# A vision transformer tower on eight cores: low parts moved to other places and engines, TensorE fillers spread, activation tables loaded by one-element calls, the gate's exponential on GpSimd

## The chip, the cores and the metric

The kernel runs on the 8 cores of one Trainium2 chip, one image on each core and no exchange between them. The time is device microseconds of the slowest core. TensorE is PE in the rows, VectorE is DVE, ScalarE is ACT, GpSimd is POOL and SyncE, which issues the transfers, is SP. TensorE runs at one of two granted clocks, 2.4 GHz (1.00 in the rows) and 1.2 GHz (0.50).

## The reference

A core embeds its 128x128 image into 64 patches, sets two class tokens ahead, and so holds S = 66 tokens of D = 192 values. An attention with complex scores follows, called the encoder below, then four layers of which layers 1 and 3 also have eight experts:

```python
scores = jnp.sqrt(sr * sr + si * si)              # encoder, 12 heads of 16
h = h + softmax(scores) @ v                       # on layernorm(h); a second layernorm follows
for i in range(4):
    nx = t5_layer_norm(h, ln1[i])                 # root mean square over 192
    h = h + softmax(q @ k.T + bias) @ v @ attn_o[i]   # 12 heads of 64
    nx = t5_layer_norm(h, ln2[i])
    y = relu(nx @ ffn_wi[i]) @ ffn_wo[i]          # 768 wide
    if i in (1, 3):                               # gates: softmax of the two largest of 8 logits
        y = y + sum(cw[:, e] * (gelu(nx @ w1[e]) @ w2[e]) for e in range(8))
    h = h + y
out = t5_layer_norm(h, ln_f)
```

## The kernel before

All 66 tokens lie on partitions; every expert is computed for all tokens and its result multiplied by a gate that is zero for the six experts not chosen. Each engine has its own list of instructions, written by hand, and semaphores alone set the order between them.

**Weights.** 52 weight tiles of 128x1152 in fp32, numbered m = 0 to 51, come in through eight buffers: `raw0` to `raw5`, `tokw` (m = 6, 14, ...) and `wc_sb` (m = 7, 15, ...). Layer 0 uses m = 0 to 4 (queries and keys in two, values, `w1`, `w2`), layer 1 uses 5 to 25, layer 2 uses 26 to 30, layer 3 uses 31 to 51. The four output matrices of attention (`o_raw`) come beside them. A tile is split for the matmuls into a rounded high part, which ScalarE copies (`high_parts`, L723), and a low part, the difference, which VectorE computes for even m and GpSimd for odd m (`low_parts`, L269). `split` has ten places, so the tile m + 10 takes the place of the tile m once it has been read. SP issues the load of m + 8 when the low part of m is done, in the order of m.

**Normalisation.** TensorE transposes the unscaled rows (L457, L459), ScalarE takes the mean square (L753), GpSimd makes the inverse root in two steps (`rstd`, L336 and L337, the second a power), and the factor is applied to the products, by ScalarE for `k_tok`, `v_tok` and `hid` (L726, L828) and by VectorE for `q_tok` (L986) and the second half of a dense `hid`.

**Attention of a layer.** Queries and keys are transposed (L464). VectorE takes the largest score of a row (`shift`, L991), TensorE subtracts it by a matmul, ScalarE takes the exponential (L804), VectorE forms one over the sum and a diagonal matrix of it (`inv_diag`, L995), a product of two tensors. The context is scaled (`ctxT`, L1002) and multiplied by `o_raw`, and the sum with the rows is written to `h_pad` (L1006).

**Feed-forward.** `hid` is transposed (L464), split into `hidT_hi` (ScalarE in dense layers, L723) and `hidT_lo` (VectorE, L894), and multiplied by `w2`. In an expert layer the router's two largest logits are found by VectorE (`gsc`, L905, is their difference), ScalarE takes its exponential (L833), VectorE makes the gates `cw` from it, and the first expert's two Gelu (L828) stand behind L833 in ScalarE's list.

**Fillers.** `warmth(n, bank)` gives TensorE n matmuls of 512 columns on a constant tile, whose result nobody reads.

## Time and profile before

| what | before |
|---|---|
| median of 3 runs (lowest to highest) | 230.8 us (230.06 to 233.85) |
| the profiled execution | 231.03 us |
| its span, slowest core | 229.5 us |
| spans of the eight cores | 221.0 to 229.5 us |
| mean granted TensorE clock of the cores | 0.885 to 0.940 |
| busy in the span: PE, DVE, ACT, POOL | 86%, 59%, 51%, 41% |
| the chain that ended last: PE, DVE, ACT, DMA, POOL | 65%, 12%, 5%, 4%, 2% |

All rows are of the slowest core, core 1. TensorE's busy time holds the fillers and what a low clock lengthens, so 86% does not say how much of the span its needed work takes. What a stage can give back is read from the idle times in brackets and from the clock of its stretch.

### The profile page before, as it was taken

What the parts mean: (1) busy time and instruction counts of PE and PEld (TensorE: products, weight loads), DVE (VectorE), ACT (ScalarE), POOL (GpSimd) and SP (SyncE); (2) the same over time, 40 slices, a digit from 0 to 9 for tenths busy, and PEclk for the clock granted to TensorE, in tenths of its full rate; (3) what the DMA queues carried; (4) which work ended last, traced back from release to release, by engine and by line L of the source; (5) the groups of instructions that cost most, each with busy time, mean ns of one, the idle gap of its engine ahead of it and who ended that gap; (6) DMA issues with size and microseconds to landing.
All of it is one profiled execution on the core that took longest, in us unless ns stands there. A gap on an engine that the chain in (4) does not pass through costs nothing.

```text
span 229.5 us, 4660 instructions; the slowest of 8 cores (221.0 to 229.5 us)
## 1 busy us (share of the span) xinstructions
PE 197.3 (86%) x1480; PEld 125.0 (54%) x1480; DVE 134.9 (59%) x264; ACT 116.7 (51%) x191; POOL 93.1 (41%) x73
## 2 busy tenths in 40 slices
PE   6779077998989899789999969799898995999991
PEld 2325062465555665347767935474655552776790
DVE  0135926446652614888999863644725578987452
ACT  0068285136627553298864643753256719983300
POOL 4103605750345004739653824005350291999001
PEclk9999755599999958958999988958999998899998
DMA  5958994236573200508589992616641051830000
GB/s 141 273 204 186 289 329 164 60 145 208 186 226 116 93 3 10 197 9 302 190 262 337 317 348 98 208 16 202 204 151 47 3 157 53 261 150 3 0 3 12
DMA packets 9837, 35.38 MB, mean 154 GB/s; under 512 B 1957, under 2 KB 2195, under 8 KB 9813
## 3 DMA queue, kind: packets, MB, share of 16 engines
q1 hardware_dynamic: 9813, 35.07, 48.1%
q8 instruction: 13, 0.21, 0.4%
q14 instruction: 11, 0.09, 0.1%
HBM read 35.01 MB, written 0.06 MB: 153 GB/s over the span
## 4 chain that ended last, share of the span: by engine, by line
PE 65%; DVE 12%; issue 9%; ACT 5%; DMA 4%; POOL 2%; SPq 1%; POOLq 0%; DVEq 0%; ACTq 0%
PE big L386 44%; PE sc L386 12%; PE tp L464 5%; DMA raw<-weights 4%; DVE gsc L905 3%; DVE split L269 2%; DVE mag L955 2%; POOL rstd L336 1%; PE tp L469 1%; DVE shift L991 1%; DVE h_pad L887 1%; ACT hid L828 1%; ACT v_tok L726 1%; PE tp L386 1%; DVE h_pad L928 1%
## 5 line engine op out<-in xcount | busy, mean ns | idle before, releaser
L269 POOL TENSOR_TENSOR split<-raw,split 128x1152 fp32r<-128x1152 f32 x20 | 56.6, 2832 | 19.5 <-ACT split L723 19.3
L723 ACT ACTIVATE split<-raw 128x1152 fp32r<-128x1152 f32 x40 | 44.7, 1156 | 3.0 <-DMA raw<-weights 3.0
L336 POOL TENSOR_SCALAR rstd<-ms 66x1 f32<-66x1 f32 x9 | 6.8, 753 | 82.6 <-ACT sq L753 82.6
L269 DVE TENSOR_TENSOR split<-raw,split 128x1152 fp32r<-128x1152 f32 x20 | 38.9, 1944 | 1.6 <-DVE h_pad L928 1.0
L386 PE MATMUL big<-split,xT_hi 128*66 128x384 f32 (+1 forms) x192 | 38.2, 374 | 0.1
L386 PE MATMUL big<-split,hidT_hi 128*66 128x192 f32 x240 | 27.4, 265 | 0.9 <-ACT hidT_hi L723 0.7
L386 PEld LDWEIGHTS big<-split,hidT_hi 128*66 128x66 f32 x240 | 23.2, 146 | 5.0 <-issue 5.0
L386 PEld LDWEIGHTS big<-split,xT_hi 128*66 128x66 f32 (+1 forms) x192 | 17.4, 144 | 13.0 <-issue 10.7
L386 PE MATMUL big<-split,xT_lo 128*66 128x384 f32 (+1 forms) x96 | 23.1, 389 | 0.0
L386 PE MATMUL big<-warm 128*128 128x512 bf16 x45 | 16.0, 491 | 3.0 <-POOL warm L339 1.7
L269 POOL TENSOR_TENSOR split<-wc_sb,split 128x1152 fp32r<-128x1152 f32 x6 | 17.0, 2839 | 1.6 <-ACT split L723 1.6
L828 ACT ACTIVATE hid<-big,rstd 66x384 f32<-66x384 f32 x20 | 10.6, 572 | 12.1 <-PE big L386 6.1
L386 PEld LDWEIGHTS big<-split,xT_lo 128*66 128x66 f32 (+1 forms) x96 | 8.6, 139 | 14.9 <-issue 14.9
L464 PE MATMUL tp<-ident,hid 66*128 66x66 f32 x120 | 11.9, 232 | 5.2 <-ACT hid L828 5.0
L1030 DVE CAST hidT_hi<-tp 128x198 fp32r<-128x198 f32 x36 | 11.4, 356 | 8.3 <-PE tp L464 7.6
L986 DVE TENSOR_SCALAR q_tok<-big,rstd 66x384 f32<-66x384 f32 x8 | 4.9, 614 | 18.2 <-PE big L386 18.2
L386 PE MATMUL big<-split,hidT_lo 128*66 128x192 f32 x120 | 14.4, 253 | 0.4 <-DVE hidT_lo L894 0.4
L726 ACT ACTIVATE xT_hi<-tp,feat_sb 128x66 fp32r<-128x66 f32 x8 | 2.5, 317 | 22.1 <-PE tp L457 15.2
L464 PEld LDWEIGHTS tp<-ident,hid 66*128 66x128 f32 x120 | 10.1, 146 | 6.7 <-issue 6.6
L894 DVE TENSOR_TENSOR hidT_lo<-tp,hidT_hi 128x198 fp32r<-128x198 f32 x40 | 12.7, 354 | 0.9 <-ACT hidT_hi L723 0.9
L386 PE MATMUL big<-o_raw,ctxT 128*66 128x192 f32 x48 | 12.5, 430 | 0.0
L386 PE MATMUL sc<-split,xT_hi 128*66 128x384 f32 (+1 forms) x64 | 12.3, 383 | 0.0
(157 smaller groups left out, 299.8 us busy)
## 6 DMA issues: line engine op xcount, KB each, us to landing
raw<-weights SPq DMA_DIRECT2D x40, 576.0 KB, 5.2
tokw<-weights SPq DMA_DIRECT2D x6, 576.0 KB, 4.9
wc_sb<-weights SPq DMA_DIRECT2D x6, 576.0 KB, 5.9
o_raw<-weights SPq DMA_DIRECT2D x4, 576.0 KB, 8.8
wc_sb<-wcomplex SPq DMA_DIRECT2D x1, 768.0 KB, 7.3
tokw<-tok_w SPq DMA_DIRECT2D x2, 288.0 KB, 4.7
bias<-bias_rows SPq DMA_DIRECT2D x1, 204.2 KB
patch_sb<-patches SPq DMA_DIRECT2D x1, 198.0 KB, 2.9
```

Of the source, the lines that this page charges most:

```text
L269: engine.tensor_tensor(w[:, 1, :], raw[m % RAW_SLOTS][:, 0:SLOT], w[:, 0, :].bitcast(F32), ALU.subtract).then_inc(lo_ready[parity], 1)
L336: done(nc.gpsimd.tensor_scalar(dst, src, eps, None, ALU.add))
L386: return nc.tensor.matmul(out_ap, lhsT, rhs, start=first, stop=last, **kw)
L464: last = nc.tensor.transpose(bank_ap[:, n * S:(n + 1) * S], src[:, j * 128:(j + 1) * 128], ident[0:S, 0:S])
L723: return nc.scalar.activation(dst, src, ACT.Copy)
L726: return nc.scalar.activation(dst, src, ACT.Identity, scale=scalar)
L828: nc.scalar.activation(hid[n % 2][:, b * HALF:(b + 1) * HALF], hid_banks(e)[b][0:S, 0:HALF], ACT.Gelu if e else ACT.Relu, scale=rstd[:, k: ...
L894: return nc.vector.tensor_tensor(dst, whole, hi.bitcast(F32), ALU.subtract)
L905: nc.vector.tensor_tensor(gsc[:, 0:1], top[:, 1:2], top[:, 0:1], ALU.subtract).then_inc(diff_ready, 1)
L955: ins = nc.vector.tensor_tensor(mag[:, g // 2, g % 2 * CT:(g % 2 + 1) * CT, :], c[:, :, 0:S], c[:, :, S:2 * S], ALU.add)
L986: nc.vector.tensor_scalar(tok["q"][:, half * HALF:(half + 1) * HALF], big[2 * half][0:S, 0:HALF], rstd[:, k:k + 1], None, ALU.mult).then_i ...
L1030: nc.vector.tensor_copy(hi[:, part_of[part], :], tiles(tp[part])).then_inc(hTd_ready, 1)
```

## The change

Which engine makes which low part, and when, is written anew. The parts m = 0, 1, 2 are VectorE's (m = 1 was GpSimd's), the others go by parity as before. GpSimd makes no part between the two layer norms of the encoder and none in a dense feed-forward, and its part of the bias waits for the encoder's transposed probabilities. VectorE leaves the score maxima of layers 0 and 2 free of a part and makes two behind `ctxT`; in a dense feed-forward it makes one behind `hid` that stood ahead of it. ScalarE makes one more high part ahead of `k_tok` in every layer.

Three calls of one element (`table_of`) stand where a function's table will be wanted later. The exponential of the gate becomes a power of e on GpSimd, which also waits for the finished gates (`cw_ready`) before its next part. The fillers of the encoder and of layer 0's start are cut into groups behind waits, and there are more of them at the starts of layers and around the dense `hid`. The first scores' transposes (`between`) stand behind two more matmuls.

```diff
+        def low_by(m):
+            return m % 2 if m > 1 else 0
...
-                if m % 2 == parity:
+                if low_by(m) == parity:
...
             done(nc.gpsimd.tensor_copy(bias_split[:, 0], bias[:, :]))
+            pool.wait_ge(pT_ready, 2)
             nc.gpsimd.tensor_tensor(bias_split[:, 1], ...
-            split_at = low_parts(nc.gpsimd, pool, 1, 0, 2)
...
             inverse_root(rstd_ln[:, 1:2], mv[:, 1, 1:2], EPS_LN).then_inc(rstd_ready, 1)
-            split_at = low_parts(nc.gpsimd, pool, 1, split_at, 4)
+            split_at = 0
...
-                    split_at = low_parts(nc.gpsimd, pool, 1, split_at, first - 2 if which == 1 else first + 1)
+                    if which == 1:
+                        split_at = low_parts(nc.gpsimd, pool, 1, split_at, first - 1)
+                    elif layer in MOE_LAYERS:
+                        pool.wait_ge(diff_ready, MOE_LAYERS.index(layer) + 1)
+                        nc.gpsimd.tensor_tensor(gsc[:, 1:2], euler[:, :], gsc[:, 0:1], ALU.pow).then_inc(ediff_ready, 1)
+                        pool.wait_ge(cw_ready, MOE_LAYERS.index(layer) + 1)
+                        split_at = low_parts(nc.gpsimd, pool, 1, split_at, first + 1)
...
             pe.wait_ge(v_ready, 1)
-            warmth(8, big[3])
+            warmth(4, big[3])
+            pe.wait_ge(csq_ready, 4)
+            warmth(3, big[3])
+            pe.wait_ge(mag_ready, 2)
+            warmth(2, big[3])
+            pe.wait_ge(root_ready, 4)
+            warmth(2, big[3])
+            pe.wait_ge(sub_ready, 2)
+            warmth(4, big[3])
...
-                warmth(8 if layer == 0 else 1, big[0])
+                if layer == 0:
+                    warmth(2, big[0])
+                    pe.wait_ge(cvar_ready, 2)
+                    warmth(2, big[0])
+                    pe.wait_ge(rstd_ready, 2)
+                    warmth(2, big[0])
+                else:
+                    warmth(4 if layer - 1 in MOE_LAYERS else 2, big[0])
...
+                    warmth(2, sc[0])
                     pe.wait_ge(hid_a_ready, hid_a_count(layer, 0))
                     tiles_T(tp[0], hid[n % 2], firsts).then_inc(hT_full, 1)
-                    warmth(1, sc[0])
+                    warmth(2, sc[0])
...
+            table_of(ACT.Exp)
             for g in range(2):
                 act.wait_ge(sub_ready, g + 1)
...
+                if layer and layer - 1 in MOE_LAYERS:
+                    table_of(ACT.Exp)
-                split_at = high_parts(split_at, first - 2)
+                split_at = high_parts(split_at, first - 1)
...
-                        act.wait_ge(diff_ready, MOE_LAYERS.index(layer) + 1)
-                        nc.scalar.activation(gsc[:, 1:2], gsc[:, 0:1], ACT.Exp).then_inc(ediff_ready, 1)
+                        table_of(ACT.Gelu)
```

GpSimd from the bias (`bias_split`) to the attention of layer 1, before. The number of `split` is m modulo ten, so `split1<-raw1` is m = 1 and `split9<-raw1` is m = 9:

```order
L364 TENSOR_TENSOR bias_split<-bias,bias_split 66x792
L269 TENSOR_TENSOR split1<-raw1,split1 128x1152
L336 TENSOR_SCALAR rstd_ln<-mv 66x1
L337 TENSOR_TENSOR rstd_ln<-rstd_ln,exponent 66x1
L269 TENSOR_TENSOR split3<-raw3,split3 128x1152
L336 TENSOR_SCALAR rstd<-ms 66x1
L337 TENSOR_TENSOR rstd<-rstd,exponent 66x1
L269 TENSOR_TENSOR split5<-raw5,split5 128x1152
L269 TENSOR_TENSOR split7<-wc_sb,split7 128x1152
L336 TENSOR_SCALAR rstd<-ms 66x1
```

and now:

```order
L372 TENSOR_TENSOR bias_split<-bias,bias_split 66x792
L341 TENSOR_SCALAR rstd_ln<-mv 66x1
L342 TENSOR_TENSOR rstd_ln<-rstd_ln,exponent 66x1
L341 TENSOR_SCALAR rstd<-ms 66x1
L342 TENSOR_TENSOR rstd<-rstd,exponent 66x1
L274 TENSOR_TENSOR split3<-raw3,split3 128x1152
L274 TENSOR_TENSOR split5<-raw5,split5 128x1152
L274 TENSOR_TENSOR split7<-wc_sb,split7 128x1152
L341 TENSOR_SCALAR rstd<-ms 66x1
```

The part of m = 1 is gone from this engine, and the parts of m = 3, 5 and 7 stand in one run behind the first inverse root of layer 0, where one stood ahead of it and two behind.

VectorE from the scaled context (`ctxT`) of layer 0 through its dense feed-forward, before:

```order
L1002 TENSOR_TENSOR ctxT<-ctxT,big01 128x198
L269 TENSOR_TENSOR split6<-tokw,split6 128x1152
L1006 TENSOR_TENSOR h_pad<-big2,h_pad 66x128
L1006 TENSOR_TENSOR h_pad<-big2,h_pad 66x2x64
L866 TENSOR_SCALAR xT_hi<-tp1,feat_sb 128x66
L872 SCALAR_TENSOR_TENSOR xT_lo<-tp0,feat_sb,xT_hi 128x66
L872 SCALAR_TENSOR_TENSOR xT_lo<-tp1,feat_sb,xT_hi 128x66
L269 TENSOR_TENSOR split8<-raw0,split8 128x1152
L1020 TENSOR_SCALAR hid0<-big01,rstd 66x384
L894 TENSOR_TENSOR hidT_lo0<-tp0,hidT_hi0 128x198
L269 TENSOR_TENSOR split0<-raw2,split0 128x1152
L894 TENSOR_TENSOR hidT_lo0<-tp1,hidT_hi0 128x198
```

and now:

```order
L1038 TENSOR_TENSOR ctxT<-ctxT,big01 128x198
L274 TENSOR_TENSOR split4<-raw4,split4 128x1152
L274 TENSOR_TENSOR split6<-tokw,split6 128x1152
L1042 TENSOR_TENSOR h_pad<-big2,h_pad 66x128
L1042 TENSOR_TENSOR h_pad<-big2,h_pad 66x2x64
L902 TENSOR_SCALAR xT_hi<-tp1,feat_sb 128x66
L908 SCALAR_TENSOR_TENSOR xT_lo<-tp0,feat_sb,xT_hi 128x66
L908 SCALAR_TENSOR_TENSOR xT_lo<-tp1,feat_sb,xT_hi 128x66
L1057 TENSOR_SCALAR hid0<-big01,rstd 66x384
L274 TENSOR_TENSOR split8<-raw0,split8 128x1152
L930 TENSOR_TENSOR hidT_lo0<-tp0,hidT_hi0 128x198
L274 TENSOR_TENSOR split0<-raw2,split0 128x1152
```

The part of m = 4, which stood ahead of `shift`, is now in front of the rows' sum, and the part of m = 8 has moved from ahead of `hid0` to the place between it and the first `hidT_lo0`.

ScalarE from the mean square (`sq,ms`) at the start of layer 1 to its first scores, before:

```order
L753 ACTIVATE sq,ms<-h_pad 66x192
L723 ACTIVATE split1<-raw3 128x1152
L723 ACTIVATE split2<-raw4 128x1152
L726 ACTIVATE k_tok<-big01,rstd 66x384
L723 ACTIVATE qkT<-tp0 128x396
L726 ACTIVATE k_tok<-big3,rstd 66x384
L723 ACTIVATE qkT<-tp1 128x396
```

and now:

```order
L788 ACTIVATE sq,ms<-h_pad 66x192
L754 ACTIVATE split1<-raw3 128x1152
L754 ACTIVATE split2<-raw4 128x1152
L754 ACTIVATE split3<-raw5 128x1152
L757 ACTIVATE k_tok<-big01,rstd 66x384
L754 ACTIVATE qkT<-tp0 128x396
L757 ACTIVATE k_tok<-big3,rstd 66x384
L754 ACTIVATE qkT<-tp1 128x396
```

A third high part, m = 13, stands ahead of the first `k_tok`.

## Rows read from the trace of the kernel before

**Rows 1.** The page's first line.

```profile
span 229.5 us, 4660 instructions; the slowest of 8 cores (221.0 to 229.5 us)
```

**Rows 2.** Timeline, encoder: start, us, engine line op, xcount, [idle before <-releaser].

```profile
21.43 0.75 DVE L955 TENSOR_TENSOR mag<-csq 66x198 f32<-66x198 f32 x2 [1.95 <-ACT csq L772]
...
22.76 4.24 DVE L955 TENSOR_TENSOR mag<-csq 66x198 f32<-66x198 f32 x2
...
23.89 2.61 POOL L269 TENSOR_TENSOR split<-raw,split 128x1152 fp32r<-128x1152 f32 x1
...
28.22 1.28 ACT L783 ACT_TABLE_LOAD   x1 [0.25 <-DVE prob L964]
...
37.90 2.81 DVE L887 TENSOR_SCALAR h_pad<-h,mv,rstd_ln 66x128 f32<-66x128 f32 x2 [1.19 <-POOL rstd_ln L337]
```

**Rows 3.** Stretch table: stretch, length, busy of engines, PEclk, DMA share, GB/s.

```profile
26.00:47.00 21.00, 14.95 (x71) 9.04 (x72) 10.63 (x20) 10.47 (x16) 8.85 (x8) 0.51 0.64 209
```

**Rows 4.** DMA issues from 21.3 to 22 us: KB each, us to landing.

```profile
raw<-weights SPq DMA_DIRECT2D x1, 576.0 KB, 16.1
```

**Rows 5.** Page, costliest groups, high-part copies: busy, mean ns | idle before, releaser.

```profile
L723 ACT ACTIVATE split<-raw 128x1152 fp32r<-128x1152 f32 x40 | 44.7, 1156 | 3.0 <-DMA raw<-weights 3.0
```

**Rows 6.** Timeline, attention of layer 0.

```profile
47.02 0.35 PE L464 MATMUL tp<-ident,k_tok 66*128 66x66 f32 x3
...
49.33 1.34 DVE L269 TENSOR_TENSOR split<-raw,split 128x1152 fp32r<-128x1152 f32 x1
...
51.30 0.36 PE L386 MATMUL sc<-shift,minus_r 66*66 66x198 f32 x2 [0.46 <-DVE shift L991]
...
59.15 0.48 DVE L1006 TENSOR_TENSOR h_pad<-big,h_pad 66x128 f32<-66x128 f32 x2 [0.38 <-PE big L386]
```

**Rows 7.** Timeline, dense feed-forward of layer 0.

```profile
64.10 0.37 PE L464 MATMUL tp<-ident,hid 66*128 66x66 f32 x3 [0.44 <-ACT hid L828]
...
65.01 0.36 DVE L894 TENSOR_TENSOR hidT_lo<-tp,hidT_hi 128x198 fp32r<-128x198 f32 x1 [0.62 <-ACT hidT_hi L723]
```

**Rows 8.** Timeline, attention of layer 1.

```profile
71.59 0.58 ACT L726 ACTIVATE k_tok<-big,rstd 66x384 f32<-66x384 f32 x1
...
78.62 0.57 DVE L995 TENSOR_TENSOR inv_diag<-ident,rc 66x396 f32<-66x396 f32 x1
```

**Rows 9.** Timeline, routers of layers 1 and 3.

```profile
93.01 3.25 DVE L905 TENSOR_TENSOR gsc<-top 66x1 f32<-66x1 f32 x1 [0.46 <-DVE top L904]
...
96.57 1.28 ACT L828 ACT_TABLE_LOAD   x1
...
98.58 1.03 PE L464 MATMUL tp<-ident,hid 66*128 66x66 f32 x6 [2.28 <-ACT hid L828]
...
191.87 0.84 PE L464 MATMUL tp<-ident,hid 66*128 66x66 f32 x6 [2.25 <-ACT hid L828]
```

**Rows 10.** Chain that ended last: start, us, engine, tile, line, matmuls.

```profile
99.62 3.47 PE sc L386 x12
103.09 2.57 PE big L386 x18
...
110.18 2.02 PE sc L386 x12
112.20 1.75 PE big L386 x18
...
192.71 2.75 PE sc L386 x12
195.46 2.47 PE big L386 x18
```

**Rows 11.** Timeline, attention of layer 2.

```profile
139.41 0.58 ACT L726 ACTIVATE k_tok<-big,rstd 66x384 f32<-66x384 f32 x1 [1.43 <-PE big L386]
...
145.06 1.28 ACT L804 ACT_TABLE_LOAD   x1 [1.02 <-PE sc L386]
```

**Rows 12.** Page, DMA issues: count, KB each, median us to landing.

```profile
raw<-weights SPq DMA_DIRECT2D x40, 576.0 KB, 5.2
```

More of the change, by code:

```diff
@@ L168, in vit_tower @@
         gsc = sb("gsc", [S, 4])
+        euler, table_bait = sb("euler", [S, 1]), sb("table_bait", [1, 2])
         cw1, cw2, cw = sb("cw1", [S, EXPERTS]), sb("cw2", [S, EXPERTS]), sb("cw", [S, EXPERTS])
@@ L212, in vit_tower @@
                              "ctxd_ready"))
-        hid_d_ready, hTd_ready, diff_ready, lg_read = (sem(n) for n in ("hid_d_ready", "hTd_ready", "diff_ready", "lg_read"))
+        hid_d_ready, hTd_ready, diff_ready, lg_read, cw_ready = (sem(n) for n in ("hid_d_ready", "hTd_ready", "diff_ready", "lg_read", "cw_ready"))
         def ffn_no(layer, e):
@@ L256, in hid_a_count @@
             return sum(2 if what else 1 for _, what in FFN[:ffn_no(layer, e)]) + 1
+        def low_by(m):
+            return m % 2 if m > 1 else 0
         def low_done(m):
-            return lo_ready[m % 2], m // 2 + 1
+            return lo_ready[low_by(m)], sum(low_by(n) == low_by(m) for n in range(m + 1))
         def low_parts(engine, wait_on, parity, at, upto):
@@ L340, in _ @@
             nc.gpsimd.memset(exponent[:, :], -0.5)
+            nc.gpsimd.memset(euler[:, :], float(_np.e))
+            nc.gpsimd.memset(table_bait[:, :], 0.0)
             nc.gpsimd.memset(ones[:, :], 1.0)
@@ L417, in rows_rest @@
                         mm(outs[b], xT_hi[halves[b], 1, :], w[halves[b], F:F + HALF], False, False)
-                if between:
-                    between()
                 pe.wait_ge(xd_ready, 2 * k + 1)
@@ L422, in rows_rest @@
                     mm(outs[b], xT_lo[:, 0, :], hi[:, b * HALF:(b + 1) * HALF], False, False)
+                if between:
+                    between()
                 for b in range(2):
@@ L526, in _ @@
                 probs_T(g)
+            warmth(2, big[3])
             for g in range(2):
@@ L608, in _ @@
                 bias_in(0)
-                warmth(8 if layer == 0 else 1, big[0])
+                if layer == 0:
[3 more added lines that the diff above has]
+                    pe.wait_ge(rstd_ready, 2)
+                    warmth(2, big[0])
+                else:
+                    warmth(4 if layer - 1 in MOE_LAYERS else 2, big[0])
                 x_transposes(k, h_pad)
@@ L745, in high_parts, with table_of @@
                 return max(at, upto)
+            def table_of(function):
+                nc.scalar.activation(table_bait[:, 1:2], table_bait[:, 0:1], function)
             def transposed_probs(before, g):
@@ L916, in expert_weights @@
                 done(nc.vector.tensor_scalar(cw2[:, :], iota[:, :], topf[:, 1:2], gsc[:, 2:3], ALU.is_equal, ALU.mult))
-                done(nc.vector.tensor_tensor(cw[:, :], cw1[:, :], cw2[:, :], ALU.add))
+                nc.vector.tensor_tensor(cw[:, :], cw1[:, :], cw2[:, :], ALU.add).then_inc(cw_ready, 1)
+                dve.wait_ge(cw_ready, i + 1)
             def add_block(layer, e):
@@ L964, in _ @@
                 nc.vector.tensor_tensor(prob[:, g], prob[:, g], bcast(mx[:, g], S), ALU.subtract).then_inc(sub_ready, 1)
+            split_at = low_parts(nc.vector, dve, 0, split_at, 3)
             for g in range(2):
@@ L980, in _ @@
                 x_tail(k)
+                dve.wait_ge(rstd_ready, k + 2)
                 split_at = low_parts(nc.vector, dve, 0, split_at, first - 7)
-                dve.wait_ge(rstd_ready, k + 2)
                 for half in range(2):
@@ L987, in _ @@
                                             ALU.mult).then_inc(qd_ready, 1)
-                split_at = low_parts(nc.vector, dve, 0, split_at, first - 5)
                 for half in range(2):
@@ L1010, in _ @@
                 x_tail(k)
-                split_at = low_parts(nc.vector, dve, 0, split_at, first - 1)
                 dve.wait_ge(rstd_ready, k + 2)
+                if layer in MOE_LAYERS:
+                    split_at = low_parts(nc.vector, dve, 0, split_at, first - 1)
                 for e in range(blocks_of(layer)):
@@ L1021, in _ @@
                                                 ALU.mult, ALU.max).then_inc(hid_d_ready, 1)
+                        split_at = low_parts(nc.vector, dve, 0, split_at, first - 1)
                         if layer in MOE_LAYERS:
```

## The prediction

> **What bounds the kernel now.** I looked first at the cores. The slowest, core 1, spans 229.5 us, the fastest 221.0 [rows 1]. All do the same work, and the mean granted clock differs from core to core, so up to 8.5 us of the time are how long TensorE ran at 1.2 GHz. The profiled execution took 231.03 us, 1.53 more than its span, and stands 0.23 above the median of 230.8; the sum below is made against 231.03.
>
> The page's chain of waits gives TensorE 65% of the span, so a gain must either take away a wait ahead of TensorE or keep its clock. I then read the timeline for what those waits are. The reader is to see four kinds. First, VectorE held up by GpSimd: two products of 66x198 take 4.24 us, while the two before them took 0.75, and they end half a microsecond after a low part on GpSimd [rows 2]. The second layer norm's two products take 2.81 in the same way [rows 2], and in the router a subtraction of one element takes 3.25 [rows 9]. Second, a table load of 1.28 ahead of the encoder's exponential [rows 2], of the first expert's Gelu [rows 9] and of layer 2's exponential [rows 11]. Third, the clock behind these waits: 0.51 from 26 to 47 us [rows 3], and after layer 1's router 12 and 18 matmuls take 3.47 and 2.57 us where the next expert's take 2.02 and 1.75 [rows 10]. Fourth, parts ahead of something urgent on VectorE and ScalarE.
>
> **Encoder and start of layer 0.** Without GpSimd's parts the products fall from 4.24 to 0.75, a gain of 3.49. The second pair (2.81) has no matched free pair in the rows; the nearest is the 0.48 of the sum with the rows [rows 6], one of whose operands is a matmul's result; I take 0.60 for it, a gain of 2.21. The table load of 1.28 moves into the time in which ScalarE waits for VectorE. Together 6.98, by which the transposes of `k_tok` at 47.02 [rows 6] would start at 40.0; the projections ahead of them, run at the low clock until now, would bring them earlier still if the clock holds.
>
> There is a new limit. ScalarE now copies m = 8 ahead of `k_tok`. Its load was issued in the window 21.3 to 22 us (at 21.4) and took 16.1 us to land [rows 4], so it is there at 37.5. One copy of 1.16 [rows 5] and one `k_tok` of 0.58 [rows 8] make 39.24, and I set the transposes at 39.5: **+7.5**. Bounds: 3.5 if only the first stall goes; above, 8.5 if the load lands a microsecond earlier, since nothing in the order of the loads ahead of it changes.
>
> VectorE's extra part of m = 1 (1.34, as [rows 6]) stands ahead of the magnitudes. I cost it at nothing, because VectorE waits for ScalarE's squares there; if that cover is gone it costs up to 1.34. GpSimd's bias part now waits for the probabilities and ends well ahead of the scores that read it; uncovered it would cost a stall like the first again, at most 3.49.
>
> **Attention of layers 0 and 2.** TensorE waited 0.46 for `shift`, which stood behind a low part of 1.34 [rows 6]: with the part gone **+0.46** in each layer. Behind `ctxT` now stand two parts for one. VectorE had 0.38 idle ahead of the sum with the rows [rows 6], so 1.34 - 0.38 = 0.96 is new on the path: **-0.96** in each (layer 2's part has the same place). Ends: nothing if the output matmuls are late, 1.34 if they are early.
>
> **Dense feed-forwards (layers 0 and 2).** The part of m = 8 now stands ahead of the first `hidT_lo`, where VectorE was idle for 0.62 [rows 7]: 1.34 - 0.62 = **-0.72** in each. The inverse root comes earlier, since GpSimd no longer meets that part. It gains nothing: TensorE's idle time ahead of the transposes is 0.44 [rows 7], and two new fillers take as much. A filler costs 0.22: 12 matmuls of 384 columns take 2.02 at the full clock [rows 10], 0.44 ns a column, times 512.
>
> **Starts of layers 1 to 3.** In layer 1 `k_tok` starts with no idle time ahead of it [rows 8]: ScalarE itself was last, and a third copy costs 1.16 [rows 5]. With one filler more **-1.4**. The same in layer 3: **-1.4**. In layer 2 ScalarE was idle for 1.43 ahead of `k_tok` [rows 11]; copy and table load are 2.44, so 1.01 is lost there, but the load of 1.28 ahead of the exponential goes [rows 11]: with 0.46 and -0.96 from above **-0.2**.
>
> **Routers.** In layer 1 TensorE waits 2.28 for the first expert's Gelu [rows 9]. Ahead of it on ScalarE stood the gate's exponential, which waited for the stalled subtraction (93.01 to 96.26), and then the table load. Now neither stands there: the load is called right after the dense relu, and ScalarE no longer asks for the gate. The 2.28 go, and with them the low clock: (3.47 - 2.02) + (2.57 - 1.75) = 2.27 [rows 10]. **+4.55**. In layer 3 the idle time is 2.25 [rows 9] and the clock (2.75 - 2.02) + (2.47 - 1.75) = 1.45: **+3.70**. GpSimd waits for the difference, makes the power and waits for the gates; queued behind are the parts of m = 15 and on, which only the third expert and later ones read. The power is priced by no row of a free one; it is off TensorE's path until the first expert's result is added, which stood at 105.66 (103.09 + 2.57 [rows 10]) and comes 4.55 earlier, some 5 us behind the difference.
>
> **The sum.** 7.5 + (0.46 - 0.96) - 0.72 - 1.4 + 4.55 - 0.2 - 0.72 - 1.4 + 3.70 = 10.8. 231.03 - 10.8 = **220.2 us**. With the encoder at its ends (3.5 or 8.5) it is 224.2 or 219.2, and with the two covers gone as well at most 229.0.
>
> **Rivals.**
>
> *Other spells of low clock go too.* The fillers are spread and more. Core 1 is 8.5 behind the fastest core [rows 1], and 2.27 + 1.45 of that is already counted, so at most 4.8 more: 215.4. For it: spells of low clock that are not counted lie at different places on the cores. Against it: the fastest core had some too, as its clock was not full either.
>
> *The weights come too late.* A later part means a later load of m + 8. GpSimd's parts in layer 1 wait for the gates, and ScalarE already waited 3.0 for a load once [rows 5]. If the expert layer is held by loads, what layer 1's router gives back is only waited for later: 220.2 + 4.55 = 224.8. In both expert layers 228.5, though layer 3 has few loads left.
>
> *The parts meet the diagonals.* In layers 1 and 3 GpSimd now runs three parts in a row, and the diagonal product at 78.62 [rows 8] is VectorE's, of two tensors. Three of 2.61 end about when it begins. If it is held up each time by a whole part, 2 x 2.61 = 5.2: 225.4. Against it: GpSimd's run begins at about 70.7, as its one part did, and 70.7 + 7.8 = 78.5, while the product is put off by the 1.4 above. The Trainium skill (GPSIMD Engine Reference, Key points) says that GpSimd shares its SBUF interfaces with VectorE, with contention for VectorE's instructions in a two-port mode or with two SBUF inputs; the diagonal product has two such inputs, and by that rule alone the time would be the 225.4. The trace agrees as to the inputs: the product that took 4.24 has two [rows 2].
>
> *The third copy waits for its load: slower than before.* ScalarE's list is in order, so where m = 13, 34 or 39 has not landed, `k_tok`, the exponentials and everything behind them wait. A load takes 5.2 us from issue to landing in the median [rows 12]. If the part that frees its buffer ends only as the layer starts, the wait is one landing in each of layers 1, 2 and 3: 15.6, so 235.8. It decides from 3.6 for each layer on (10.8 / 3). For it: the first such load took 16.1 [rows 4]. Against it: between issue and the layer's start lies a whole feed-forward, 12.4 us in layer 0 (59.15 to 71.59 [rows 6, 8]), and the idle time of all 40 copies was 3.0 [rows 5].
>
> *The change does not do what it says.* The fillers stand behind waits, and TensorE may be idle between two of them long enough that the clock falls as before. Then only the waits go: 3.72 of the routers is lost and 0.5 of the encoder (6.98 for 7.5), 224.4.
>
> **How the numbers follow.** The forecast of 220.2 has a chance of 0.48, with its own range 217 to 224. The other spells of low clock have 0.12 (215.4), late weights in one layer 0.12 (224.8) and in both 0.04 (228.5), the diagonals 0.08 (225.4), fillers that do not hold the clock 0.10 (224.4), the copies that wait 0.06 (235.8). The range 213.5 to 226.0 leaves out the last, both layers' late weights, half of the diagonals and the outer ends, about 0.18. A measurement of this kernel can tell 2%, 4.6 us, from no change. Faster by more than that is below 226.2: the forecast, the other spells, most of the single late layer and of the fillers, half of the diagonals, 0.83. Slower by more is above 235.4, 0.06, which leaves 0.11 for no difference.
>
> **What would show it.** After the change the second pair of magnitudes should take 0.75 and the second norm's products about 0.60; the transposes of layer 0's `k_tok` should come near 39.5, right after ScalarE's copy of m = 8, with a granted clock near 1 ahead of them. The first expert's transposes should have no idle time ahead of them in layers 1 and 3, and the 30 matmuls behind them should take about 3.8 us. `hidT_lo` and the sum with the rows should stand behind low parts without idle time on VectorE. A wait of ScalarE's copies for loads of more than some 5 us in all, a diagonal product over 2 us, or a granted clock of 0.5 behind the encoder's fillers would each prove a step wrong.

## The result and the profile after

The changed kernel took 219.85 us in the median (219.24 to 223.01) against 230.81 before: a ratio of 0.953, interval 0.944 to 0.962. The forecast was 220.2. The profiled execution took 219.95 us; its slowest core is core 2, where before it was core 1. The page's lines that answer to those of before (the head, the busy times, the chain by engine, the inverse root's sum):

```profile
span 218.4 us, 4715 instructions; the slowest of 8 cores (209.3 to 218.4 us)
...
PE 201.2 (92%) x1500; PEld 125.3 (57%) x1500; DVE 120.4 (55%) x265; ACT 116.8 (53%) x193; POOL 96.5 (44%) x76
...
PE 72%; issue 8%; ACT 7%; DMA 4%; DVE 4%; SPq 1%; POOL 1%; POOLq 0%; ACTq 0%; DVEq 0%
...
L341 POOL TENSOR_SCALAR rstd<-ms 66x1 f32<-66x1 f32 x9 | 1.9, 216 | 71.0 <-ACT sq L788 71.0
```

VectorE's share of the chain of waits falls from 12% to 4% and TensorE's rises from 65% to 72%: waits for VectorE went. The sum on GpSimd ahead of each power takes 216 ns in the mean, where it had been 753.

The total hides that the terms missed in both directions. I cut both profiles at the first transpose of the rows of each stage (L457 before, L470 after), and give the slowest core and, in brackets, all eight. The lengths are differences of such starts. A spell below is a stretch in which the granted clock was low.

| stage, us | before, core 1 (all) | after, core 2 (all) | change of the slowest | forecast |
|---|---|---|---|---|
| start to the encoder's first scores | 19.8 (19.1 to 24.3) | 25.6 (19.9 to 25.6) | +5.7 | 0 |
| first scores to layer 0 | 20.8 | 14.2 | -6.6 | with the next: -7.0 |
| attention of layer 0 | 19.0 (18.4 to 23.2) | 16.6 (16.6 to 18.9) | -2.4 | |
| dense feed-forward of layer 0 | 8.9 (8.9 to 9.8) | 9.1 (9.1 to 9.2) | +0.3 | +0.7 |
| attention of layer 1 | 19.2 (16.0 to 19.2) | 16.4 (16.4 to 18.1) | -2.8 | +1.4 |
| feed-forward of layer 1 | 47.2 (45.0 to 47.2) | 40.5 (40.5 on all) | -6.7 | -4.55 |
| attention of layer 2 | 21.6 (17.1 to 21.6) | 24.5 (21.3 to 24.5) | +2.9 | +0.2 |
| dense feed-forward of layer 2 | 8.5 (8.5 to 9.4) | 9.2 (9.1 to 9.2) | +0.7 | +0.7 |
| attention of layer 3 | 16.1 (16.0 to 16.1) | 18.4 (18.4 on all) | +2.3 | +1.4 |
| feed-forward of layer 3 and end | 48.5 (48.4 to 49.7) | 44.0 (43.9 to 44.0) | -4.5 | -3.7 |

Two stages need a word at once. The 25.6 ahead of the first scores lie in code that the change leaves alone, but for two small memsets on GpSimd: on core 2 the clock was low there, on core 6 it was not. The stretch table of both cores, from 7 us until their first scores run (PEclk is the third number from the end):

```profile
7.00:26.00 19.00, 15.85 (x50) 5.70 (x50) 5.93 (x13) 6.24 (x10) 1.62 (x3) 0.65 0.81 237
...
7.00:20.70 13.70, 11.17 (x58) 4.86 (x61) 5.44 (x13) 5.74 (x10) 1.11 (x3) 1.00 0.76 232
```

This spell was on one core of eight before (core 3, 24.3) and on four after, so it fell on the slowest core by chance or by a shift too small to see. The kernel before with one wait more (e10 below) has it on four cores too; e8 takes it up. Layer 1's attention took 19.2 on core 1 only because of a spell at 80 us, also on cores 6 and 7; where the clock held it was 16.0 before and 16.4 after.

In the encoder VectorE is no longer held up. The timeline of core 2, which answers to [rows 2, 6]:

```profile
27.83 0.75 DVE L992 TENSOR_TENSOR mag<-csq 66x198 f32<-66x198 f32 x2 [3.23 <-ACT csq L807]
...
29.16 0.63 DVE L992 TENSOR_TENSOR mag<-csq 66x198 f32<-66x198 f32 x2
...
30.37 1.05 DVE L1001 TENSOR_TENSOR prob<-prob,mx 66x396 f32<-66x396 f32 x2
...
30.77 1.28 ACT L780 ACT_TABLE_LOAD   x1
...
32.17 0.94 ACT L819 ACTIVATE prob<-prob 66x396 f32<-66x396 f32 x2
...
38.55 0.60 DVE L923 TENSOR_SCALAR h_pad<-h,mv,rstd_ln 66x128 f32<-66x128 f32 x2 [1.19 <-POOL rstd_ln L342]
...
43.88 0.35 PE L477 MATMUL tp<-ident,k_tok 66*128 66x66 f32 x3
```

The second pair of magnitudes takes 0.63 for 4.24, the second norm's products 0.60 for 2.81. The table load begins beside VectorE's subtraction (30.37) but still holds the exponential until 32.17. From the first scores to the transposes of `k_tok` it is 18.3 us (25.6 to 43.9) for 27.2 (19.8 to 47.0).

Layer 2 begins badly. ScalarE loads the table, makes three copies, and `k_tok` is late:

```profile
123.39 1.28 ACT L780 ACT_TABLE_LOAD   x1
...
124.80 3.25 ACT L754 ACTIVATE split<-raw 128x1152 fp32r<-128x1152 f32 x3
...
128.66 0.45 PE L477 MATMUL tp<-ident,k_tok 66*128 66x66 f32 x3 [2.05 <-ACT k_tok L757]
...
131.09 0.88 PE L399 MATMUL sc<-qkT 64*66 64x66 f32 x12
...
162.62 0.52 PE L399 MATMUL sc<-qkT 64*66 64x66 f32 x12
```

TensorE stands idle for 2.05 us, and behind it the clock is low: 12 products of the scores take 0.88, where the same in layer 3 (162.62) take 0.52. The wait is 2.04 to 2.05 on all eight cores; over the stage the granted clock is 0.65 on four of them and 0.84 on the others. Core 2 in this stage and in layer 3's attention (0.91):

```profile
122.40:146.90 24.50, 22.41 (x144) 14.70 (x144) 9.35 (x20) 12.07 (x21) 4.89 (x4) 0.65 0.26 86
...
156.10:174.50 18.40, 17.12 (x145) 10.52 (x143) 6.69 (x17) 10.25 (x19) 8.61 (x5) 0.91 0.28 102
```

In the router the difference of the two logits takes 0.15 us where it took 3.25 [rows 9], the first expert's transposes start without idle time ahead, and GpSimd's next part begins only when the gates are done (90.97):

```profile
86.84 0.15 DVE L941 TENSOR_TENSOR gsc<-top 66x1 f32<-66x1 f32 x1
...
87.14 0.55 POOL L387 TENSOR_TENSOR gsc<-euler,gsc 66x1 f32<-66x1 f32 x1 [3.17 <-DVE gsc L941]
...
87.86 0.59 PE L477 MATMUL tp<-ident,hid 66*128 66x66 f32 x6
...
90.81 0.16 DVE L953 TENSOR_TENSOR cw<-cw 66x8 f32<-66x8 f32 x1
...
91.18 3.86 POOL L274 TENSOR_TENSOR split<-wc_sb,split 128x1152 fp32r<-128x1152 f32 x1 [3.49 <-ACT split L754]
```

### The profile page after: what moved, and what is told of

Same layout as the page of the kernel before. It is cut to its first block, busy times and chain, and to the rows that moved or that the text cites. A ratio compares the mean times of both kernels' runs of the same rounds, so it can differ in the third digit from the quotient of the medians.

```text
span 218.4 us, 4715 instructions; the slowest of 8 cores (209.3 to 218.4 us)
## 1 busy us (share of the span) xinstructions
PE 201.2 (92%) x1500; PEld 125.3 (57%) x1500; DVE 120.4 (55%) x265; ACT 116.8 (53%) x193; POOL 96.5 (44%) x76
## 4 chain that ended last, share of the span: by engine, by line
PE 72%; issue 8%; ACT 7%; DMA 4%; DVE 4%; SPq 1%; POOL 1%; POOLq 0%; ACTq 0%; DVEq 0%
PE big L399 49%; PE sc L399 15%; PE tp L477 6%; DMA raw<-weights 4%; ACT split L754 2%; DVE split L274 2%; PE tp L482 1%; POOL bias_split L372 1%; PE tp L399 1%; ACT v_tok L757 1%; ACT k_tok L757 1%; ACT probT L754 1%; DVE hidT_lo L930 1%; ACT L780 1%; PE tp L470 0%
## 5 line engine op out<-in xcount | busy, mean ns | idle before, releaser
L274 POOL TENSOR_TENSOR split<-raw,split 128x1152 fp32r<-128x1152 f32 x19 | 61.3, 3254 | 5.8 <-ACT split L754 5.8
L274 DVE TENSOR_TENSOR split<-raw,split 128x1152 fp32r<-128x1152 f32 x21 | 36.8, 1756 | 2.9 <-DVE h_pad L965 1.4
L399 PE MATMUL big<-split,xT_hi 128*66 128x384 f32 (+1 forms) x192 | 36.6, 364 | 0.3 <-ACT xT_hi L757 0.3
L341 POOL TENSOR_SCALAR rstd<-ms 66x1 f32<-66x1 f32 x9 | 1.9, 216 | 71.0 <-ACT sq L788 71.0
L399 PEld LDWEIGHTS big<-split,hidT_hi 128*66 128x66 f32 x240 | 21.8, 137 | 3.9 <-issue 3.7
L399 PE MATMUL big<-warm 128*128 128x512 bf16 x59 | 20.4, 479 | 3.2 <-POOL warm L344 1.7
L274 POOL TENSOR_TENSOR split<-wc_sb,split 128x1152 fp32r<-128x1152 f32 x6 | 20.5, 3414 | 3.5 <-ACT split L754 3.5
L757 ACT ACTIVATE xT_hi<-tp,feat_sb 128x66 fp32r<-128x66 f32 x8 | 2.5, 316 | 22.1 <-PE tp L470 19.0
L930 DVE TENSOR_TENSOR hidT_lo<-tp,hidT_hi 128x198 fp32r<-128x198 f32 x40 | 12.6, 353 | 0.0
L399 PEld LDWEIGHTS big<-split,hidT_lo 128*66 128x66 f32 x120 | 11.7, 137 | 1.6 <-issue 1.6
L399 PEld LDWEIGHTS big<-warm 128*128 128x128 bf16 x59 | 6.0, 119 | 11.1 <-issue 9.7
L866 ACT ACTIVATE hid<-sc,rstd 66x384 f32<-66x384 f32 x16 | 8.4, 574 | 5.5 <-PE sc L399 5.3
```

Of the source, the lines that this page charges most:

```text
L274: engine.tensor_tensor(w[:, 1, :], raw[m % RAW_SLOTS][:, 0:SLOT], w[:, 0, :].bitcast(F32), ALU.subtract).then_inc(lo_ready[parity], 1)
L399: return nc.tensor.matmul(out_ap, lhsT, rhs, start=first, stop=last, **kw)
L757: return nc.scalar.activation(dst, src, ACT.Identity, scale=scalar)
L866: nc.scalar.activation(hid[n % 2][:, b * HALF:(b + 1) * HALF], hid_banks(e)[b][0:S, 0:HALF], ACT.Gelu if e else ACT.Relu, scale=rstd[:, k: ...
L930: return nc.vector.tensor_tensor(dst, whole, hi.bitcast(F32), ALU.subtract)
```

## The experiments

Theory: the stalls of VectorE by GpSimd are what the change took away; the spread fillers keep the clock; in layer 2 the late `k_tok` costs its wait and then the clock. The rivals are named with each run. Beside these runs the kernel before took 232.1 to 233.6 us in the median, so each run is set against the one that ran beside it. Stages are those of the table, on all eight cores of each profile.

### Layer 2: e1, e2, e11, e12

e1 takes both additions at the start of layer 2 back:

```diff
-                if layer and layer - 1 in MOE_LAYERS:
-                    table_of(ACT.Exp)
-                split_at = high_parts(split_at, first - 1)
+                split_at = high_parts(split_at, first - (2 if layer == 2 else 1))
```

> The changed kernel, but layer 2 begins as before the change: two high copies ahead of the first k_tok, and no one-element exponential. From one start of the transposes of the rows to the next, attention of layer 2 takes 24.5 us on four cores of the changed kernel and 21.3 on the other four; before the change 17.1 to 21.6. Theory A (ScalarE comes late with k_tok, TensorE waits 2.05, and the clock falls behind that wait): the wait is gone, the clock holds, 16.5 to 18 us on nearly all cores, and the kernel is 4 to 7 us faster than the changed one (213 to 216). Rival B (the clock falls because of what lies at the end of the expert layer or in its four fillers): still 21 to 24 us, time 219 to 220.5. Rival C (only the wait costs, the clock falls by chance): 2.4 us less, 19 to 22 us, time 217 to 218.

Measured: 213.03 us (212.02 to 214.99), ratio to before 0.915 (0.905 to 0.925), clear of the 0.953 of the changed kernel. Attention of layer 2: 17.2 to 18.1 us on seven cores, 19.3 on one. `k_tok` is ready when TensorE comes (core 3; no bracket at 126.48):

```profile
123.31 2.21 ACT L754 ACTIVATE split<-raw 128x1152 fp32r<-128x1152 f32 x2
...
125.52 0.58 ACT L757 ACTIVATE k_tok<-big,rstd 66x384 f32<-66x384 f32 x1
...
126.48 0.37 PE L477 MATMUL tp<-ident,k_tok 66*128 66x66 f32 x3
```

e2 leaves them in and fills the wait:

```diff
+                        if layer == 2 and half == 0 and what == "k":
+                            warmth(8, big[0])
                         pe.wait_ge(ready, 2 * layer + half + 1)
```

> The changed kernel with eight fillers more in layer 2, between the transposes of q_tok and those of k_tok, where TensorE waits 2.05 us for ScalarE. They write a bank that VectorE has read by then. Theory A, in the form that idle time is what lets the clock fall: the wait stays, but the clock holds, attention of layer 2 takes 18.5 to 20 us on all cores, the kernel is 2 to 5 us faster. If the clock falls for another reason (B): 21 to 25 us as in the changed kernel, and no gain or a small loss from the fillers.

Measured: 214.58 us, ratio 0.921 (0.911 to 0.930). Attention of layer 2: 18.9 us on every core. The timeline of core 3, and its stretch table:

```profile
126.13 1.89 PE L399 MATMUL big<-warm 128*128 128x512 bf16 x8
...
127.63 0.56 ACT L759 ACTIVATE k_tok<-big,rstd 66x384 f32<-66x384 f32 x1
...
128.33 0.37 PE L477 MATMUL tp<-ident,k_tok 66*128 66x66 f32 x3 [0.31 <-ACT k_tok L759]
```

```profile
122.00:140.90 18.90, 17.50 (x152) 10.40 (x151) 9.12 (x20) 11.72 (x21) 4.96 (x4) 1.00 0.32 116
```

`k_tok` is as late as in the changed kernel, but TensorE's idle time is 0.31 for 2.05 and the granted clock is 1.00. So with the clock held the two additions cost about 1.7 us (18.9 against 17.2 on the one core of e1 whose clock is 1.00 in this stage), and the clock behind the wait costs 2.4 to 5.6 more (21.3 to 24.5 against 18.9). Rivals B and C both fall.

e11 takes the one-element call alone away, e12 the third copy alone, each by its lines of e1's edit.

> The changed kernel without the one-element exponential at the start of layer 2, three high copies left: TensorE's wait for k_tok falls from 2.05 to about 0.8 us and 1.28 for the table is paid ahead of the exponential instead. If the length of the wait decides over the clock: 17.5 to 19 us for the attention of layer 2 on most cores. If any wait there lets it fall: 20 to 24.

> The changed kernel with two high copies for three ahead of k_tok in layer 2, the one-element exponential left: the wait for k_tok falls from 2.05 to about 0.9 us. If the length of the wait decides over the clock: 16.5 to 18.5 us for the attention of layer 2 on most cores, less than e11 by up to 1.28, the table's load. If any wait there lets it fall: 20 to 24.

Measured, one run each: e11 216.95 us, layer 2's attention 18.7 on three cores, 20.0 to 22.1 on five. e12 215.12 us, 17.7 to 18.6 on five, 19.0, 20.3 and 22.0 on the others. Either one alone brings part of the loss; the clock then falls on some cores and holds on others. The length of TensorE's wait for `k_tok` does not decide which: in e12 it is 0.98 to 1.00 us on all eight cores, and the clock of the stage is 1.00 on four and 0.69 to 0.91 on the others; in e11 it is shorter, 0.52 to 0.58, on six cores, and there the clock is 0.91 or 0.83. That filling the wait holds the clock is shown (e2); what else decides between the cores stays open.

### The encoder: e3, e4

e3 puts the fillers back as they were:

```diff
-            warmth(4, big[3])
-            pe.wait_ge(csq_ready, 4)
-            warmth(3, big[3])
...
-            warmth(4, big[3])
+            warmth(8, big[3])
...
-                    warmth(2, big[0])
-                    pe.wait_ge(cvar_ready, 2)
...
+                    warmth(8, big[0])
```

> The changed kernel with the encoder's and layer 0's fillers as before the change: eight in one go ahead of the probabilities, eight ahead of layer 0's row transposes, none behind waits. From the start of the encoder's scores to the first transposes of layer 0's k_tok it took 26.8 us before and takes 17.2 to 17.6 in the changed kernel. Theory A (stalls 7.0, and the clock, held by the spread fillers, the rest): 19.5 to 21 us, with a granted clock near 0.5 for 15 us or more on all cores, and 2 to 4 us lost. Rival B (the clock holds by itself once the stalls are gone): 17 to 18 us, no change. Rival C (fillers are all of it): over 24 us.

Measured: 220.12 us (before, beside it, 233.06). From the first scores to `k_tok`'s transposes 18.7 to 20.2 us; the changed kernel has 17.6 to 19.0. (The lengths expected here and in e4 start at a later row of the same products, 0.4 to 0.7 us on.) That is between A and B: the spreading is worth about a microsecond there, and nothing that the time of the kernel shows.

e4 puts the low parts back and leaves the fillers spread:

```diff
-            return m % 2 if m > 1 else 0
+            return m % 2
...
-            pool.wait_ge(pT_ready, 2)
...
+            split_at = low_parts(nc.gpsimd, pool, 1, 0, 2)
...
-            split_at = 0
+            split_at = low_parts(nc.gpsimd, pool, 1, split_at, 4)
```

> The changed kernel with the encoder's low parts as before: m = 1 on GpSimd behind the bias, which does not wait for the probabilities, and m = 3 between the second layer norm and layer 0. Fillers stay spread. Theory A (the stalls are worth 3.5 and 2.2 by themselves): 21 to 24 us from the scores to the transposes of layer 0's k_tok, the second pair of magnitudes at 4 us again, 3.5 to 6 us lost. Rival B (the stalls only mattered for the clock, which the fillers now keep): 18 to 20 us, 1 to 2 us lost.

Measured: 225.39 us, ratio 0.967 (0.958 to 0.977), some 5.5 slower than the changed kernel. It shows the two stalls apart by itself. The magnitudes were stalled on cores 0, 1 and 4 (one pair at 4.3 to 5.0 us), and there the stretch takes 24.7 to 25.3; on the five others, all with the early spell, no pair took over 1.30, and it takes 21.4 to 22.3. The norm's products took 2.81 on all eight. Core 1 and core 7:

```profile
23.42 4.30 DVE L992 TENSOR_TENSOR mag<-csq 66x198 f32<-66x198 f32 x2
...
37.27 2.82 DVE L923 TENSOR_SCALAR h_pad<-h,mv,rstd_ln 66x128 f32<-66x128 f32 x2 [1.19 <-POOL rstd_ln L342]
```

```profile
28.82 0.62 DVE L992 TENSOR_TENSOR mag<-csq 66x198 f32<-66x198 f32 x2
...
38.58 2.81 DVE L923 TENSOR_SCALAR h_pad<-h,mv,rstd_ln 66x128 f32<-66x128 f32 x2 [1.19 <-POOL rstd_ln L342]
```

By the means of these groups, which differ in the early spell too, the first stall is worth roughly 3.0 us (25.1 against 22.0; forecast 3.49). What e4 puts back besides is worth 3.9 (22.0 against 18.2 on the changed kernel's four cores with the spell; forecast 2.21 for the second stall). About 1.8 of it is the stall itself: from the norm's products to the rows' transposes 2.70 to 2.71 us, where these four cores take 0.84 to 1.17. Most of the rest is the clock behind it: TensorE waits 2.08 ahead of the rows' transposes on core 7 of e4, and from there to `k_tok`'s transposes the clock is 0.54, where it is 0.96 on core 2 of the changed kernel.

### The routers: e5, e6, e10

e5 undoes the part that the forecast was built on, the gate's exponential and the table:

```diff
-                        table_of(ACT.Gelu)
+                        act.wait_ge(diff_ready, MOE_LAYERS.index(layer) + 1)
+                        nc.scalar.activation(gsc[:, 1:2], gsc[:, 0:1], ACT.Exp).then_inc(ediff_ready, 1)
...
-                        pool.wait_ge(diff_ready, MOE_LAYERS.index(layer) + 1)
-                        nc.gpsimd.tensor_tensor(gsc[:, 1:2], euler[:, :], gsc[:, 0:1], ALU.pow).then_inc(ediff_ready, 1)
```

> The changed kernel with the gate's exponential on ScalarE again, between the dense relu and the first expert's Gelu, and without the one-element Gelu; GpSimd makes no power but still waits for the gates before its next part, so VectorE's subtraction is not stalled. The feed-forward of layer 1 takes 40.5 us on every core of the changed kernel and 45.0 to 47.2 before, that of layer 3 42.1 against 46.1 to 47.5. Theory A (the order on ScalarE, with its two table loads, is what TensorE waited for): 43 to 46 and 44.5 to 47, time 223 to 230. Rival B (the stalled subtraction alone made the gate late): 40.5 to 42 and 42 to 43.5, time 220 to 222.

Measured: 218.91 us (before, beside it, 232.09), feed-forwards of 40.5 and 42.3 us on every core. (Here and below layer 3's is counted to the end of VectorE's last operation, which makes 42.0 in the changed kernel and 46.1 to 47.4 before.) Theory A falls. The timeline of core 5:

```profile
85.71 0.20 ACT L868 ACTIVATE gsc<-gsc 66x1 f32<-66x1 f32 x1 [1.54 <-DVE gsc L940]
...
86.62 1.28 ACT L864 ACT_TABLE_LOAD   x1 [0.71 <-PE sc L397]
...
87.92 1.05 ACT L864 ACTIVATE hid<-sc,rstd 66x384 f32<-66x384 f32 x2
...
89.01 0.59 PE L475 MATMUL tp<-ident,hid 66*128 66x66 f32 x6
```

ScalarE has the difference at once and the exponential takes 0.20. The load of 1.28 begins only when the first expert's products are there, so the Gelus come that much later; but TensorE is at the second expert's products until 89.07, the Gelus end at 88.97, and the transposes (89.01) find no idle time ahead of them.

e6 leaves out GpSimd's wait for the gates, one line:

```diff
-                        pool.wait_ge(cw_ready, MOE_LAYERS.index(layer) + 1)
```

> The changed kernel without GpSimd's wait for the finished gates: its part of m = 15 starts right behind the power and may stall VectorE's gate arithmetic. Theory A (VectorE's gates are off TensorE's path now): 40.5 and 42.1 us as in the changed kernel to within 0.3, time 219 to 220.5. Rival B (the wait is what saves the stage): over 42 and 43.5, time 222 or more.

Measured: 232.54 us, as slow as the kernel before beside it (232.09). Layer 1's feed-forward takes 47.9 to 50.2 on six cores and 40.6 and 40.7 on two, layer 3's 47.9 to 49.6 on all. My theory A said 40.5; it falls too. Core 4:

```profile
86.59 3.10 DVE L942 CAST topf<-topi 66x8 f32<-66x8 uint32 x1
...
87.00 2.66 POOL L274 TENSOR_TENSOR split<-wc_sb,split 128x1152 fp32r<-128x1152 f32 x1
...
91.29 0.56 PE L476 MATMUL tp<-ident,hid 66*128 66x66 f32 x6 [1.49 <-DVE hidT_lo L929]
...
91.47 1.86 DVE L949 TENSOR_SCALAR cw<-iota,topf,gsc 66x8 f32<-66x8 f32 x1
...
93.89 2.49 DVE L952 TENSOR_TENSOR cw<-cw 66x8 f32<-66x8 f32 x1
...
99.25 0.89 PE L476 MATMUL tp<-ident,hid 66*128 66x66 f32 x6 [3.53 <-DVE hidT_lo L929]
```

GpSimd's part starts behind the power, and VectorE's cast, two of the gate's small operations and, behind them in VectorE's list, the split of the transposed `hid` are late: TensorE waits 1.49 and 3.53 for `hidT_lo`. The gates are off TensorE's path; the splits that stand behind them in the same list are on it.

e10 puts that wait, and nothing else, into the kernel before:

```diff
+                    if which == 2 and layer in MOE_LAYERS:
+                        pool.wait_ge(cw_ready, MOE_LAYERS.index(layer) + 1)
                     split_at = low_parts(nc.gpsimd, pool, 1, split_at, ...
```

> The kernel before with one thing of the change: in layers 1 and 3 GpSimd waits for the finished gates before its next low parts (there m = 13 and 15, m = 39 and 41, since its part ahead of the router is made later in this kernel). Theory A (the wait alone gives the routers' gain): feed-forward of layer 1 from 45 to 47 down to 42 to 43.5, as e7, where m = 13 was late as well; that of layer 3 from 46 to 47.5 down to 42.5 to 43; the time 224 to 227. Rival B (the gain needs the gate's exponential off ScalarE or the Gelu's table early): over 44.5 and 45.5 us, 229 or more.

Measured: 224.38 us (223.08 to 226.66) where the kernel before took 233.62 beside it. Feed-forward of layer 1 43.1 us on six cores, 43.7 and 44.0 on two (45.0 to 47.2 without), of layer 3 42.4 on all (46.1 to 47.4). By these medians one wait gives 9.2 us, where the whole change gave 11.0.

### The third copy: e7

e7 has e1's edit and in layers 1 and 3 too takes the third copy back, and with it GpSimd's part of the same tile:

```diff
-                split_at = high_parts(split_at, first - 1)
+                split_at = high_parts(split_at, first - (2 if layer else 1))
...
-                        split_at = low_parts(nc.gpsimd, pool, 1, split_at, first - 1)
+                        split_at = low_parts(nc.gpsimd, pool, 1, split_at, first - (2 if layer else 1))
```

> As e1, and in layers 1 and 3 too two high copies ahead of k_tok for three. The changed kernel takes 16.4 us for the attention of layer 1 and, in e1, 16.6 to 18.3 for that of layer 3; before, 16.0 in both where the clock held. If the third copy was on the path (forecast: 1.16 each): 15.9 to 16.2 us in both, and 211.5 to 213. If the wait of 0.54 for k_tok is taken up elsewhere: still 16.4 and 16.6, and 213.

Measured: 216.66 us, slower than e1's 213.03. Attention of layer 1 falls from 16.4 to 15.7, that of layer 3 from 16.6 to 15.8 (the copy costs 0.7 to 0.8), but layer 1's feed-forward rises from 40.5 to 43.0 or more. The view of waits of the slowest core, first of the changed kernel, then of e7 (total, times, longest):

```profile
ACT split L754 <- DMA raw<-weights: 3.9, 3, 2.5
```

```profile
ACT split L754 <- DMA raw<-weights: 9.6, 7, 3.8
```

Without the early copy the part of m = 13 comes behind the gates, the load of m = 21 that waits for it lands at 99.5 us (core 4 of e7, where the feed-forward begins at 81.2) and not at 91.8 (core 2 of the changed kernel, where it begins at 81.9), and ScalarE waits for loads 9.6 us, not 3.9. In layer 1 the third copy costs 0.7 in one stage and saves 2.5 in the next; in layer 3 it costs 0.8 and saves 0.4 (42.0 for 42.4).

### The early spell and the best version: e8, e9

```diff
                 if k == PATCH_K // 2:
+                    warmth(4, big[0])
...
+            warmth(6, big[0])
             pe.wait_ge(bias_cols_ready, 1)
...
-            warmth(2, big[0])
+            warmth(6, big[0])
             pe.wait_ge(xa_ready, 1)
```

> As e7, with fillers ahead of three waits in the first 15 us, which the change did not touch: four ahead of the second half of the patch weights, six ahead of the bias columns, four more ahead of the encoder's products. In one to five of eight cores of each kernel the first scores start at 24 to 27 us, not at 20 to 21, with a granted clock of 0.5 from the patch embedding on. Theory A (idle time in the patch embedding lets the clock fall there): first scores at 20 to 22 us on all cores, and the slowest core is 3 to 6 us earlier, 206 to 209. Rival B (chance, or another cause): some cores at 24 to 27 as before, 211 to 213.

Measured: 213.11 us, e7's copies included, 3.5 under e7 but not the 206 to 209 of theory A. The first scores start at 20.3 to 21.8 us on all eight cores, in e7 at 25.3 to 27.3 on four. The spell goes where the idle time is filled, and it is nothing that the change did.

> e1 (layer 2 begins without the one-element exponential and with two high copies) with the early fillers of e8; layers 1 and 3 keep the third copy. From the stages of e1 and e8: first scores at 20 to 22 us on all cores, attention of layer 2 at 17 to 18, feed-forward of layer 1 at 40.5, of layer 3 at 42.1. If the stages add up, 205 to 209 us, 5 us under e1 and about 12 under the changed kernel. If the early spell of low clock was not what made the slowest core of e1, 211 to 213.

Measured: 212.38 us (211.25 to 215.94), ratio 0.907 (0.900 to 0.914): 0.046 under the changed kernel's 0.953, the best of all. First scores at 19.9 to 21.0 on all cores, layer 2's attention 17.8 to 18.0 on seven of eight, the expert stages as expected; but the time is no 205 to 209. Attention of layer 0 takes 18.1 to 19.8 on five cores and of layer 1 18.1 on two: the spells come on other cores at other waits, and the slowest of eight has one. From e1 it cannot be told apart by the time.

## The prediction against the runs

**Encoder (+7.5): the stalls near the forecast, the table load not, and the clock left out.** From the first scores to `k_tok`'s transposes the stretch gave 8.8 (27.2 to 18.3). The two stalls gave 3.6 (from the second magnitudes to the subtraction) and 1.5 (from the norm's products to the rows' transposes), 5.1 of the 5.70 forecast. "The table load of 1.28 moves into the time in which ScalarE waits for VectorE" failed. Before, on core 1:

```profile
27.58 1.05 DVE L964 TENSOR_TENSOR prob<-prob,mx 66x396 f32<-66x396 f32 x2
...
29.51 0.96 ACT L783 ACTIVATE prob<-prob 66x396 f32<-66x396 f32 x2
```

From the subtraction's start to the exponential's it was 1.93, and it is 1.80 now (30.37 to 32.17), the same on all eight cores of each: 0.13 of 1.28. The one-element call stands behind the root of the maxima in ScalarE's list, so its load begins only 0.16 ahead of the end of the subtraction's first half. What made up for it is the clock, for which the forecast had 0.5 (7.5 for 6.98): 2.0 us from the exponential to the norm's products (0.85 for 0.50), and 2.3 from the rows' transposes to `k_tok`'s (0.96 for 0.51). Ahead of the second magnitudes 0.7 was lost, as core 2 still was in the early spell. About 1 us of the gain is the spread fillers' (e3). The landing of m = 8, which I took for the limit, was one only on cores without the early spell: on core 6 it came at 35.8 and ScalarE waited 1.33 for it, on core 2 not at all.

**Routers (+4.55 and +3.70): layer 3's size was near (4.5), layer 1's 2.2 short (6.7), and the reason was wrong.** The failing step is "the load is called right after the dense relu, and ScalarE no longer asks for the gate". Undone, it changes nothing (e5). The step that I priced at nothing, GpSimd's wait for the gates, carries it (e6, e10). In the kernel before, the stall of 3.25 [rows 9] did reach TensorE through ScalarE, as I read it. But without the stall the exponential and the load have time enough: TensorE was at the second expert's products until 96.30 (core 1).

```profile
95.42 0.88 PE L386 MATMUL big<-split,xT_lo 128*66 128x384 f32 x4
```

And with ScalarE off that path but no wait, the stalls meet the next operations of VectorE's list, and the splits behind them are late (e6); I had not asked what VectorE had behind the subtraction. The 2.2 more in layer 1 come from the earlier part of m = 13, a gain that I had nowhere: where that part is late, the stage takes 43.1 for 40.5, with the rest of the change (e7, five cores) and without it (e10, six cores).

**Layer 2 (-0.2): failed.** The step is "ScalarE was idle for 1.43 ahead of `k_tok`". That row [rows 11] was taken on core 1, in a spell of low clock; on core 2 of the same execution, with the clock full, `k_tok` followed the copies with no idle time:

```profile
131.90 2.21 ACT L723 ACTIVATE split<-raw 128x1152 fp32r<-128x1152 f32 x2
...
134.14 0.58 ACT L726 ACTIVATE k_tok<-big,rstd 66x384 f32<-66x384 f32 x1
```

So 2.44 of new work stood on the path at once, and the wait brought the low clock that I had counted nowhere: 2.9 on the slowest core, up to 7.4 from where the clock had held (17.1 to 24.5). e1 gives it back.

**Starts of layers 1 and 3 (-1.4 each).** In layer 1 it was 0.4 to 0.7 (16.0 to 16.4; e7 15.7), as TensorE's wait for `k_tok` is 0.54. In layer 3 it was 2.3, with the same wait and a short spell of low clock later in the stage, in 12 loads of `ctxT`, 3.17 for 1.82 on core 0 of e1. That the wait brings this spell is not shown: in layer 1 the clock stays at 1.00 behind the same wait on six of eight cores.

```profile
161.09 0.37 PE L477 MATMUL tp<-ident,k_tok 66*128 66x66 f32 x3 [0.54 <-ACT k_tok L757]
...
170.41 3.17 PEld L399 LDWEIGHTS big<-o_raw,ctxT 128*66 128x66 f32 x12 [0.56 <-issue]
```

**Attention of layer 0, dense feed-forwards.** Of layer 0's 2.4, 2.3 lie ahead of `k_tok`'s transposes and are the clock named above; behind them it is 12.4 us for 12.6. The wait for `shift` is gone and VectorE's sum has no idle time ahead of it, as forecast (55.90 below; TensorE waits 0.69 for it). Layer 2's feed-forward lost 0.7, as forecast; layer 0's only 0.3: the 0.44 of idle time ahead of its transposes [rows 7] went with the earlier inverse root, a gain that I had set off against two fillers, and layer 2 had no such idle time.

```profile
55.90 0.48 DVE L1042 TENSOR_TENSOR h_pad<-big,h_pad 66x128 f32<-66x128 f32 x2
...
56.32 0.25 PE L470 MATMUL tp<-ident,h_pad 66*128 66x66 f32 x1 [0.69 <-DVE h_pad L1042]
```

**The rivals.** Late weights did not come about, but e7 shows where they would have, in layer 1, and what held them off. The diagonals: on every core all eight products took 0.57 us; GpSimd's run ended ahead of them. The Trainium skill's sentence on two inputs (GPSIMD Engine Reference, Key points) was therefore not put to the test by them, and no run here shows what a part beside a diagonal costs. The copies that wait for a load had the right engine and the wrong cause: in layer 2 they were late by their own length. The rival that fillers would not hold the clock came true in layer 2, where they stood in the wrong place.

**The sum.** That 219.95 lies 0.25 from 220.2 is chance: the early spell cost the slowest core 5.7, layer 2 2.7 more than forecast and layer 3's start 0.9, and the routers, the clock behind the encoder and layer 1's attention, which had a spell before, gave back what was missing.

## What to carry to other kernels

An engine stalled by another holds up all that stands behind it in its own list, so price a stall by that list too, and not only by the stalled result's reader. A table load called early gains only as much as it begins earlier, here 0.13 of 1.28 us. Read the slack of a stage on a core whose clock was full there, since a low clock on one engine makes idle time on the others that is not to be spent. TensorE's wait of 2.05 us in layer 2 cost 2.4 to 5.6 us in the clock behind it, and fillers inside that very wait held the clock on all eight cores.

## What the hardware showed that was not expected

One small cast on VectorE (66x8, one input in SBUF) was held for 3.10 us on core 4 of e6 and took 0.17 on core 6, each begun 0.4 us ahead of GpSimd's recorded start:

```profile
85.57 0.17 DVE L942 CAST topf<-topi 66x8 f32<-66x8 uint32 x1
...
85.98 2.66 POOL L274 TENSOR_TENSOR split<-wc_sb,split 128x1152 fp32r<-128x1152 f32 x1
```

Both cores run the same list, and the stage takes 50.2 us on the first and 40.7 on the second. A stall of this kind is thus neither certain nor confined to operations of two tensors, and one profile that lacks it does not clear the place.
